# One VectorE operation for all four dense heads in a product-key attention tower, with the order of steps placed anew

## The diff under test

The shift of the scores is one operation per side for all four dense heads, where it was one per side and head; the scaling of the dense outputs is one operation each for keys and values, where it was one each per head. The per-head scalar becomes a broadcast operand of a `tensor_tensor`. All values of `TICKS` but SyncE's and VectorE's `dense` are new, so steps of the parts are interleaved in another order on TensorE, VectorE and ScalarE; no step's own work changes beside the two named.

```diff
 TICKS = {
...
-    "PE dense": (3.37, 3.37, 5.88, 6.27, 20.74, 26.98, 26.98, 26.98, 29.06, 29.25, 29.25, 31.46, 31.86, 31.86, 32.51,
+    "PE dense": (0, 3, 7.03, 7.03, 12.99, 18.74, 23.13, 27.03, 28.17, 28.74, 30.61, 30.61, 30.61, 30.61, 30.87,
...
-    "PE after": (5.38, 6.16, 9.37, 18.7, 28.52, 31.57, 32.42, 47.18, 48.38, 50.63, 61.16, 72.67, 76.24, 94, 105.31,
-        108.55, 109.99, 109.99, 110,),
+    "PE after": (4.1, 4.1, 12.21, 19.82, 28.03, 29.43, 31.05, 38.46, 47.51, 50.7, 68.38, 69.04, 84.47, 95.47, 100.59,
+        103.68, 109.48, 109.48, 110,),
-    "DVE mixer": (5.68, 24.21, 24.21, 25.6, 25.6, 31.18, 37.8, 40.44, 42.41, 47.8, 49.15, 53.06, 66.48, 66.58, 79.24,
-        93.77, 99.3, 99.3, 99.3, 99.3,),
+    "DVE mixer": (21.67, 29.93, 29.93, 32.17, 32.17, 32.17, 32.17, 33.6, 44.96, 58.3, 60.18, 69.88, 74.76, 74.76,
+        86.03, 90.11, 95.61, 96.34, 98.69, 100.09,),
-    "DVE select": (1.95, 10.6, 12.36, 24.36, 33.18, 46.07, 46.79, 47.31, 47.77, 51.68, 51.68, 68.89, 96.46, 98.7,
-        100.29, 101.87, 106.66, 106.66, 106.66,),
+    "DVE select": (2.02, 15.23, 29.08, 32.91, 32.91, 54.36, 54.36, 58.8, 65.06, 65.55, 70.5, 70.5, 96.62, 105.06,
+        105.06, 106.81, 107.22, 107.84, 108.47,),
...
-    "DVE after": (6.95, 15.99, 15.99, 29.13, 36.55, 38.05, 44.26, 48.01, 55.36, 62.71, 70.06, 75.74, 80.49, 99.99,
-        100.6, 106.58, 109.64,),
+    "DVE after": (14.79, 31.06, 31.06, 32.34, 33.87, 38.06, 43.81, 57.19, 65.27, 66.76, 81.71, 81.71, 87.69, 98.64,
+        103.66, 103.71, 105.05,),
 }
...
                 for h in range(DENSE):
                     g = GATHERED + h
                     V.match_replace(cand3[:, h, :], fin[:, g, 8:16], cand2[:, g, :], LOWEST)
-                    for side in range(2):
-                        V.tensor_scalar(sd[:, h, :, side, :], scores[:, side * HEADS + g, :].rearrange("p (b k) -> p b k", k=BLOCK),
-                                        top_s[:, side * HEADS + g, 0:1], None, ALU.subtract)
+                for side in range(2):
+                    heads = slice(side * HEADS + GATHERED, (side + 1) * HEADS)
+                    V.tensor_tensor(sd[:, :, :, side, :], scores[:, heads, :].rearrange("p h (b k) -> p h b k", k=BLOCK),
+                                    top_s[:, heads, 0:1].unsqueeze(2).to_broadcast([T, DENSE, BLOCKS, BLOCK]), ALU.subtract)
...
-                for h in range(DENSE):
-                    g = GATHERED + h
-                    V.tensor_scalar(kk[:, g, :], ps_acc[:, h * T:h * T + D], einv[k][:, g:g + 1], None, ALU.mult)
-                    ins = V.tensor_scalar(vv[k][:, g, :], ps_acc[:, h * T + D:(h + 1) * T], einv[k][:, g:g + 1], None, ALU.mult)
+                by_head = ps_acc[:, :].rearrange("p (h d) -> p h d", h=DENSE)
+                for to, cols in ((kk, slice(0, D)), (vv[k], slice(D, 2 * D))):
+                    ins = V.tensor_tensor(to[:, GATHERED:HEADS, :], by_head[:, :, cols],
+                                          einv[k][:, GATHERED:HEADS].unsqueeze(2).to_broadcast([T, DENSE, D]), ALU.mult)
                 ins.then_inc(dense_out_ready, 1)
```

More of the change, by code:

```diff
@@ L47 @@
     "SP after": (82,),
[L48 to L54, removed]
@@ L55 @@
-    "ACT after": (12.21, 12.21, 16.98, 21.96, 31.67, 32.18, 36.38, 37.11, 46.31, 58.2, 69.08, 82.66, 85.97, 90.94,
[9 rows of a table removed]
-    "DVE mixer": (5.68, 24.21, 24.21, 25.6, 25.6, 31.18, 37.8, 40.44, 42.41, 47.8, 49.15, 53.06, 66.48, 66.58, 79.24,
-        93.77, 99.3, 99.3, 99.3, 99.3,),
-    "DVE select": (1.95, 10.6, 12.36, 24.36, 33.18, 46.07, 46.79, 47.31, 47.77, 51.68, 51.68, 68.89, 96.46, 98.7,
-        100.29, 101.87, 106.66, 106.66, 106.66,),
-    "DVE sums": (39.04, 40.5, 42.92, 48.64, 62.18, 78.51, 87.75, 104.54, 104.54, 104.54, 104.54, 104.54, 104.54,
-        109.64, 109.64, 110,),
+    "ACT mixer": (16.13, 19.7, 19.7, 23.28, 25.41, 29.72, 36.19, 39.74, 48.94, 61.01, 75.43, 94.99,),
@@ new lines @@
+    "ACT select": (12.78, 63.47,),
+    "ACT dense": (8.07, 8.07, 17.18, 17.18, 17.18, 20, 25.46, 30.86, 31.7, 32.42, 32.42, 34.49, 35.14, 35.49, 37.1,
+        58.23, 65.9, 70.91, 77.19, 77.19, 86.04, 88.53, 88.55, 98.39, 109.77, 109.97, 109.97, 109.97, 109.97, 109.97,
+        109.97, 109.97, 109.97, 109.97, 109.97, 109.97, 109.97,),
+    "ACT sums": (17.08, 17.08, 17.08, 17.08, 24.36, 24.36, 24.36, 25.68, 33.74, 54.41, 54.87, 70.73, 70.73, 74.45,
+        83.11, 93.01, 100.37, 106.61, 107.24, 109.87,),
@@ new lines @@
+    "ACT after": (15.77, 16.09, 17.31, 21.57, 31.75, 34.74, 35.86, 37.06, 49.78, 57.14, 71.84, 77.49, 86.37, 87.94,
[9 rows of a table added]
+    "DVE mixer": (21.67, 29.93, 29.93, 32.17, 32.17, 32.17, 32.17, 33.6, 44.96, 58.3, 60.18, 69.88, 74.76, 74.76,
+        86.03, 90.11, 95.61, 96.34, 98.69, 100.09,),
+    "DVE select": (2.02, 15.23, 29.08, 32.91, 32.91, 54.36, 54.36, 58.8, 65.06, 65.55, 70.5, 70.5, 96.62, 105.06,
+        105.06, 106.81, 107.22, 107.84, 108.47,),
+    "DVE sums": (40.91, 46.88, 79.55, 82.92, 82.92, 88.56, 90.4, 90.4, 93.09, 94.65, 101.29, 101.55, 108.64, 108.64,
+        110, 110,),
```

## The program it belongs to

```python
sim = einsum('pbnhd,pkhd->pbnhk', q, pk_keys)        # two sides, 64 keys each
scores, idx = top_k(sim, 16)
score = scores[0][..., :, None] + scores[1][..., None, :]
final_scores, pk_idx = top_k(score, 16)              # the 16 best pairs of keys
w = softmax(final_scores)
k = einsum('bnhk,bnhkd->bnhd', w, keys_table[ind])
v = einsum('bnhk,bnhkd->bnhd', w, values_table[ind])
...                                                  # causal attention with q, k, v
```

## The kernel as it stood

| what | value |
|---|---|
| time, median of 3 (lowest to highest) | 13029.54 us (13021.07 to 13033.06) |
| the profiled execution's own time | 13034.83 us |
| span of the profiled execution | 13032.7 us |
| TensorE (PE) busy | 10719.6 us, 82% |
| VectorE (DVE) busy | 10247.5 us, 79% |
| ScalarE (ACT) busy | 9979.8 us, 77% |
| GpSimd (POOL) busy | 8593.0 us, 66% |
| mean granted TensorE clock | 0.897 |

### Its profile

The page is one execution under the profiler, slowest core; times in us unless marked ns, Lnnn a source line. Parts: engine busy times, 40 slices in busy tenths (PEclk is TensorE's granted clock), DMA queues, the critical chain, the costliest instruction groups (busy, mean ns, idle before and its releaser), DMA issues.

```text
span 13032.7 us, 279503 instructions
## 1 busy us (share of the span) xinstructions
PE 10719.6 (82%) x65702; PEld 7942.2 (61%) x66850; DVE 10247.5 (79%) x48800; ACT 9979.8 (77%) x25732; POOL 8593.0 (66%) x8324
## 2 busy tenths in 40 slices
PE   3888888888888888888888888888888888888887
PEld 2666666666666666666666666666666666666665
DVE  4887887788888887887787777788778788887775
ACT  3777777777777777777777777777777777777776
POOL 3666666666666666666666666666666666666665
PEclk9898888899988998898889888899899899989988
DMA  4222232222222222322222222222222222222222
GB/s 61 65 59 60 59 64 57 58 62 64 58 59 65 60 58 60 64 59 58 59 64 58 58 58 65 59 58 60 64 58 59 63 62 58 59 65 59 58 59 49
DMA packets 397896, 783.76 MB, mean 60 GB/s; under 512 B 170544, under 2 KB 205488, under 8 KB 395952
## 3 DMA queue, kind: packets, MB, share of 16 engines
q0 software_dynamic: 268288, 547.36, 20.1%
q1 hardware_dynamic: 127920, 217.36, 7.8%
HBM read 558.59 MB, written 4.19 MB: 43 GB/s over the span
## 4 chain that ended last, share of the span: by engine, by line
PE 56%; DVE 16%; ACT 11%; issue 10%; DVEq 4%; ACTq 2%; SPq 1%; POOL 0%; DMA 0%; another core or an unknown queue 0%; POOLq 0%
PE bank L1095 19%; PE bank L1065 9%; PE bank L1057 6%; ACT short L767 5%; PE bank L1061 4%; DVEq L1111 4%; DVE top_i L1192 3%; DVE picked L1190 3%; PE bank L911 2%; ACT kv L801 2%; DVE top_s L1196 2%; ACTq L592 2%; PE bank L955 2%; DVE top_s L1186 2%; PE bank L1031 1%
## 5 line engine op out<-in xcount | busy, mean ns | idle before, releaser
L554 POOL DMA_INDIRECT kv<-memory_table,rows x8192 | 8455.8, 1032 | 4166.4 <-issue 2471.7
L1095 PEld LDWEIGHTS bank<-table,wgt 128*128 128x128 f32 x32768 | 4415.0, 199 | 505.3 <-issue 68.0
L1095 PE MATMUL bank<-table,wgt 128*128 128x128 f32 x32768 | 4519.4, 283 | 0.0
L781 ACT ACTIVATE wgt<-bank 128x512 f32<-128x512 f32 x4096 | 2425.2, 592 | 1576.2 <-PE bank L1065 1565.5
L767 ACT ACTIVATE short<-bank,short_col 128x512 bf16<-128x512 f32 x4096 | 2789.5, 681 | 4.3 <-remote 4.3
L801 ACT ACTIVATE kv<-kv,weight 128x128 f32<-128x128 f32 x8192 | 2524.1, 397 | 2.6 <-DMA kv<-memory_table,rows 2.6
L1065 PE MATMUL bank<-short,push_down 128*128 128x512 bf16 x4093 | 1619.2, 396 | 625.9 <-ACT short L767 472.2
L1057 PE MATMUL bank<-tiles,pick_stair 128*128 128x512 bf16 x3968 | 1584.1, 399 | 0.9 <-ACT short L767 0.9
L1061 PE MATMUL bank<-tiles,pick_keys 128*128 128x512 bf16 x3079 | 1244.0, 404 | 304.4 <-ACT wgt L781 247.7
L1065 PEld LDWEIGHTS bank<-short,push_down 128*128 128x128 bf16 x4096 | 401.1, 98 | 1533.0 <-issue 1511.5
L1456 DVE TENSOR_TENSOR kv<-kv 128x1024 f32<-128x1024 f32 (+2 forms) x1536 | 1193.3, 777 | 34.7 <-ACT kv L801 2.6
(11 more groups left out here) (277 smaller groups left out, 17570.0 us busy)
## 6 DMA issues: line engine op xcount, KB each, us to landing
kv<-memory_table,rows POOLq DMA_INDIRECT x8192
tiles<-tiles SPq DMA_DIRECT2D x384, 256.0 KB
tiles<-tiles SPq DMA_DIRECT2D x256, 192.0 KB
tiles<-tiles SPq DMA_DIRECT2D x256, 128.0 KB
tiles<-tiles SPq DMA_DIRECT2D x256, 64.0 KB
table<-memory_table SPq DMA_DIRECT2D x32, 256.0 KB, 16.3
out<-h SPq DMA_DIRECT2D x128, 32.0 KB
feat<-feature_table,feat_idx POOLq DMA_INDIRECT x128, 3.3
```

The costliest lines, as they stand in the source:

```text
L554: pool.indirect_dma_start(kv[:, h, t, :], None, memory_table, bass.IndirectOffsetOnAxis(rows[k][:, h, t:t + 1], 0)).then_inc(kv_landed[h], 16)
L781: nc.scalar.activation(wgt[u % 2][:, :, :].rearrange("p h t -> p (h t)"), ps_s[:, :], ACT.Exp).then_inc(wgt_ready, 1)
L1095: ins = mm(ps_acc[:, h * T:(h + 1) * T], wgt[u % 2][:, h, :], table[:, h, unit_of(u)[3], :], start=(u == 0 and h == 0), stop=(u == UNITS - ...
```

## Forecast, written ahead of the run

The prediction took TensorE, with 56% of the chain of waits, as the engine others mostly wait for; about 70 us off the path plus a guessed 20 us gave 12,940 us, range 12,800 to 13,070.

## Timing with the edit

Change in run time: +0.59%.

The changed kernel takes 13,101.19 us (median of 5, 13,091.64 to 13,121.0) against 13,029.54 us before: 1.0059 times the time before, 95% interval 1.0045 to 1.0073. It is slower by about 72 us, where 12,940 us was forecast.

A forecast was written before the change was run, and what follows sets the result against it.

The forecast's parts named there:

- Each new operation was priced at 0.42 us: On VectorE: each merged shift or scaling over 256 columns, priced from existing tensor_tensor operations of 419 ns and 692 ns.
- 347 us of VectorE's work were to go: Score shifts (2.18 us) and output scalings (2.21 us) less four new operations: 2.71 us per sequence, over 128 sequences.
- A fifth of it was to lie on the path, 70 us: Of the 347 us removed from VectorE, 0.2 comes off the path, following VectorE's 16% chain share plus 4% in drains.
- That a shorter scaling would lengthen this wait: VectorE's 246.5 us wait for the scores after the scaling grows, as the scores wait for TensorE's query product.
- The new order was to bring another 20 us: Guessed gain from key turning straight behind TensorE's query product and the mixer's first normalization ahead of VectorE's attention copy.
- The strongest way to the other side: New order starves TensorE: late prob_t copy costs 0.8 us per sequence, 102 us added, about 13,080 us; slower given 0.2.
- two moved steps at the start of the round: Turning of the keys straight behind the query product on TensorE; mixer's first normalization ahead of the attention copy on VectorE.

## Looking back

### Why the prediction was wrong

The forecast was 12,940 us, 90 us faster; the change made the kernel 72 us slower (13,101.2 against 13,029.5 us, 1.0059 times). The main cause is the new order of steps, by way of TensorE's clock: in 94 of 120 rounds the granted clock falls from 2.4 to 1.2 GHz about 75 us into the round, 3.0 to 4.9 us behind the start of the score product (the mixer's result times the score weights). The last matrix product of the experts follows it, and the dense accumulation (the sum over pairs of keys) behind both takes 1.95 us in place of 1.05 us. Before, 11 rounds have a fall in that part of the round; it begins at the score product or ahead of it. TensorE works 16.43 us of a round at 1.2 GHz, before 14.73 us; half of the difference, 0.85 us a round or 109 us over 128 rounds, is lost by estimate, and the rest of the round got 0.26 us shorter. Two runs took the fall away and left the rest of the order alone. With the last expert product one unit of dense matmuls (128 pairs of keys) later, the same work took 13,022.5 us; with three more full-size bf16 matmuls in each round beside that product, more work took 13,021.4 us. In both, no round of 120 had the fall, and 79 and 80 us came back.

Point by point:

- **Each new operation was priced at 0.42 us.** Right: 0.414 to 0.424 us.
- **347 us of VectorE's work were to go.** Too large. With the merged operations in the old order VectorE's busy time fell by 217 us (10,247.5 to 10,030.1). The sum multiplied a duration by a count, but short operations in a row overlap. In the timeline of the kernel before (start, us), each of the eight output scalings lasts 0.27 us and the next starts 0.19 to 0.20 us after it:

```profile
6109.12 0.27 DVE L1445 TENSOR_SCALAR vv<-bank,einv 128x64 f32<-128x64 f32 x1
6109.31 0.27 DVE L1444 TENSOR_SCALAR kk<-bank,einv 128x64 f32<-128x64 f32 x1
6109.51 0.27 DVE L1445 TENSOR_SCALAR vv<-bank,einv 128x64 f32<-128x64 f32 x1
```

- **A fifth of it was to lie on the path, 70 us.** The direction was right, the size too large. The merged operations in the old order took 13,010.5 us, 0.9979 times before (27 us, 12% of the 217); VectorE's wait for the scores grew from 246.5 to 365.4 us, so 119 us of the other 190 became waiting there. That a shorter scaling would lengthen this wait, the prediction had said. In the new order they were worth more, 0.47 points, about 61 us.
- **The new order was to bring another 20 us.** This is the step that failed, and it was a guess without a row. With the old operations the new order takes 13,177.8 us, 1.0106 times before, about 138 us more; with the merged operations it costs 1.0059/0.9979 = 0.80%, about 104 us. The prediction looked at two moved steps at the start of the round and did not ask what the new order does to TensorE's clock, though the page showed a mean grant of 0.897.
- **The strongest way to the other side** was that the copy of prob_t, placed behind the mixer's steps, held the attention matmuls back by 0.8 us, for 13,080 us. The measured 13,101 us came near that time by another mechanism: TensorE waited for this copy 0.9 us in the whole kernel before and 1.3 us after, and the attention product starts 22.21 us into the round before and 22.02 us after (medians).

What stays open: why the fall comes in this order. The same two products stand back to back in the old order, where 109 of 120 rounds keep the clock. In the old order with merged operations, a unit of dense matmuls and a wait put ahead of the score product raised the rounds with a fall from 6 to 100 of 120; so what precedes the products has a part in it.

But that kernel took 12,945.9 us, 65 us less than without the unit: at the start of its rounds TensorE worked 10.94 us at half clock in place of 13.62 us, which offset the fall, and idle time went besides. By medians it is also 155 us faster than the changed kernel, with as much of a fall: from the score product to the last accumulation both take 28.9 us, and ahead of the score product it takes 69.81 us where the changed kernel takes 70.91 us. So the fall alone does not tell how an order fares; the half clock of the whole round has to be counted.

The other way round, taking the fall out of the changed kernel by the later expert product lengthened the half clock at the start from 12.72 to 15.16 us. What ties the start of a round to the end of the one before was not tried, and single rounds show no link of one sign: in the kernel before, the clock is down for 11.17 us of the first 30 us of a round that follows a fall and 19.56 us of the others; in the kernel with the unit it is 17.44 us behind a fall and 10.24 us otherwise.

Of the changed kernel's loss against the merged operations in the old order (91 us by medians), the two runs without the fall leave 11 to 12 us unexplained.

### What to carry to other kernels

A new order of steps is a change of its own: cost it apart from the operations that it comes with, and look at the granted clock of each stretch where TensorE's matmuls move, not only at which engine waits. Where many short operations stand in a row, count their starts, not their durations. An engine that gets faster off the path turns its gain into a longer wait; here about an eighth came through in the old order.

### What the runs showed of the hardware

- In the changed kernel TensorE's clock fell in a stretch in which TensorE had hardly been idle: in each of 120 rounds, with the fall or without, one wait of 0.53 us in the 5 us from the transpose ahead of the score product to the end of the last expert product. These matmuls use 64 rows (score product), 128 rows, and one row (the experts' bias) of the array. Three more bf16 matmuls with 128 rows and 512 columns among them kept the clock up in 120 of 120 rounds. The granted clock is 0.5 or 1.0 in every record. The Trainium skill, "TensorE: Matmul & The Clock Gate", section "What's actually happening", has the clock released by activity and knows two states; on the two states the trace agrees. Its section on oscillation in real kernels puts the fall down to idle gaps between bursts of matmuls; here the fall came behind matmuls with one wait of 0.53 us among them.
- The half clock is not spread evenly over a round: before, 12.88 of its 14.73 us lie in the first 30 us. In the changed kernel, moving the last expert product, 73 us into the round, back by one unit of dense matmuls also changed the clock 20 to 30 us into the rounds (mean 0.78 to 0.64).
